# A perceiver layer on one core: TensorE's unread products in the last stage are left out

## The chip, the core and the metric

One core of a Trainium2 chip runs the whole program. The metric is the device time of one execution in microseconds (us). Five engines work side by side, each through its own list of instructions in order: TensorE (PE), VectorE (DVE), ScalarE (ACT), GpSimd (POOL) and SyncE (SP, which issues most DMAs). They wait for each other on semaphores alone.

## What is computed

The input `x` is 32 sequences of 64 rows with 128 columns. Three layers follow each other, each added to `x`:

```
x = x + xattn(layernorm(x), ctx, ctx)     # softmax attention, causal, 16 heads of 8
x = x + attn(layernorm(x))                # linear attention, 128 elu features a head
x = x + ffn(layernorm(x))                 # gated, with 4-bit blocks
...
def fp4_linear(x, w):
    return einsum('bsk,nk->bsn', fp4_quant_dequant(x), fp4_quant_dequant(w))
h = silu(fp4_linear(x, w_gate)) * fp4_linear(x, w_up)     # 352 columns
return fp4_linear(h, w_down)
```

`fp4_quant_dequant` takes blocks of 16 numbers, divides each by a sixth of its largest magnitude, rounds to the grid 0, 0.5, 1, 1.5, 2, 3, 4, 6 and multiplies back.

## The kernel before

The 2,048 rows of `x` are 16 tiles of 128 rows, taken in 8 pairs `p` of two tiles; `t` counts tiles. `x` stays in SBUF (`xall`). Each engine's program is an order written out by hand: calls such as `l_feature(7, 9); f_up(10); l_oT(15)`, in which the prefix names the layer (`x_`, `l_`, `f_`), and the arguments the pair or tile. The three layers of different pairs overlap, so that for most of the run TensorE, VectorE, ScalarE and GpSimd all have work. Only the feed-forward steps of the last tiles, with the last steps of the linear attention, are left at the end.

In that last stage a pair passes through these steps:

- `f_xqT(p)` (line 716): TensorE transposes the quantised rows into the PSUM bank `FA`, ScalarE copies them to `fxT` (line 953).
- `f_gate(t)` and `f_up(t)` (lines 727, 740): two products of 128x352 each. From tile 12 (`ENDS`) on they go to the banks `LF` and `XS`, columns 0 to 1023.
- ScalarE's tanh (`fth`, line 959), VectorE's `f_silu` (line 1228), and the product with `up`, by GpSimd (`f_h`, line 423) or, for tiles 14 and 15, by VectorE (`f_h_last`, line 1234).
- Quantising of `h`: VectorE's `q_scales` (lines 1180, 1185, 1188), GpSimd's division (line 432), ScalarE's Square (`he`, line 974), VectorE's `q_round` (lines 1194, 1197), GpSimd's multiplication back (line 444, `hy`).
- `f_hqT(t)` (line 747): TensorE transposes `hy` in three parts, ScalarE copies them to `hqT` (line 979).
- `f_down(p)` (line 752): six products of 128x128 for a pair, which VectorE's `f_out` (line 1239) adds to `xall`, and SyncE stores. For tiles 14 and 15 each tile has its own `f_down_last(t)`, `f_out_last(t)` (line 1245) and store.

A float32 product stands in the trace as two instructions, so that `f_down(p)` is x12 there; a transpose is one.

The program of TensorE also holds products whose result nobody reads. `busy(bank, n)` (line 768) multiplies `idle`, a tile of zeros in bfloat16, with a column of it spread to 512, `n` times, into the third bank of `LF` (columns 1024 to 1535). `busy_first(n)` (line 773) issues them at ten places of the first stage, 25 in all. `busy_last(n)` (line 777) waits until VectorE has done with all features of the linear attention (`l_p`), and issues them at nine places of the last stage, 28 in all: 1, 3, 2, 2, 3, 2, 8, 5 and 2.

Of the kernel before, what the change touches and what calls it, by code (L numbers as in the profile page):

```python
# [39 lines left out]
PAIRS = T // 2  # L40
# [23 lines left out]
NF = len(FEATURES)  # L64
# [27 lines left out]
def perceiver(nc, x, ctxT, consts, w1, w2, rows, stacked, ffn, out):  # L92
    with ExitStack() as stack:
# [3 lines left out]
        def ps(name, shape, dt=F32):  # L97
            return stack.enter_context(nc.psum_tensor(name, shape, dt))

        sem = {n: stack.enter_context(nc.semaphore(n)) for n in EVENTS}  # L100
# [91 lines left out]
        LF = ps("LF", [P, 3 * 512])  # L192
# [22 lines left out]
        def feature(p, c):  # L215
            which, units, at = (FEATURES if p < LATE else FEATURES_LATE)[c]
            n = 512 * len(units)
            if at == 2:
                return which, units, at, XS[:, 0:n], prob[:, 1, 0:n]
            return which, units, at, LF[:, 1024 * at:1024 * at + n], ebuf[:, 1024 * at:1024 * at + n]  # L220
# [19 lines left out]
        def f_bank(t):  # L240
            return XA if t in FOREIGN else FA

        def gate_bank(t):
            return f_bank(t) if t < ENDS else (LF, XS)[t % 2][:, 0:512]
# [7 lines left out]
        def l_bank(t):  # L252
            return XA if t in AWAY else LA
# [4 lines left out]
        def cols(s):  # L258
            return slice(P * s, P * s + P)
# [235 lines left out]
        def _(pe):  # L495
            held = {}

            def take(bank, event, value):

                if bank in held:  # L500
                    pe.wait_ge(sem[held[bank][0]], held[bank][1])
                held[bank] = (event, value)
# [133 lines left out]
            def l_feature(p, c):  # L636
                which, units, at, banks, _ = feature(p, c)
                if p == 0:
                    pe.wait_ge(sem["pst_made"], 1)
                    pe.wait_ge(sem["ones_made"], 1)  # L640
                for g in sorted(set(u % G if which == "k" else u // 2 for u in units)):
                    pe.wait_ge(sem[f"l_g{g}"], 48 * (p + 1))
                take("XS" if at == 2 else ("LF", at), "l_p", NF * p + c + 1)
                for n, u in enumerate(units):
                    bank = banks[:, 512 * n:512 * n + 512]
                    if which == "k":
                        s, g = u // G, u % G
                        last = pe.matmul(bank, st[:, p % 2, g, 2 * P + P * s:3 * P + P * s], pst[:, g, :, :],  # L648
                                         start=True, stop=True)
                    else:  # L650
                        for i in range(2):
                            h = 2 * u + i
                            last = pe.matmul(bank[:, 2 * P * i:2 * P * i + 2 * P], pst[:, h // CH, h % CH, :],  # L653
                                             st[:, p % 2, h // CH, 0:2 * P], start=True, stop=True)
                last.then_inc(sem["l_f"], 1)
# [19 lines left out]
            def l_oT(t):  # L675
                p, s = t // 2, t % 2
                pe.wait_ge(sem["l_kv"], t + 1)
                pe.wait_ge(sem["l_p"], NF * (p + 1))
                take("XA" if t in AWAY else "LA", "l_oT", t + 1)
                for h in range(H):  # L680
                    j, a = h % CH, h // CH
                    last = pe.matmul(l_bank(t)[32 * j:32 * j + 32, P * a:P * a + P], kv[:, s, h, :], qp[:, h, cols(s)],  # L682
                                     start=True, stop=True)
                last.then_inc(sem["l_oT_psum"], 1)

            def l_o(p):
                pe.wait_ge(sem["l_oT"], 2 * p + 2)
                take("LA", "l_an", p + 1)
                w = CH * EXTRA
                for s in range(2):  # L690
                    for a in range(CH):
                        for b in range(2):
                            at = H * EXTRA * s + w * a
                            last = pe.matmul(LA[half[b], at:at + w], loT[:, s, P * a + S * b:P * a + S * b + S],
                                             pick[:, b, :], start=True, stop=True)
                last.then_inc(sem["l_o_psum"], 1)

            def l_anT(p):
                pe.wait_ge(sem["l_an"], p + 1)
                take("LA", "l_anT", p + 1)  # L700
                for s in range(2):
                    last = pe.transpose(LA[:, cols(s)], lan[:, s, :], ident)
                last.then_inc(sem["l_anT_psum"], 1)

            def l_out(p):
                pe.wait_ge(sem["l_anT"], p + 1)
                take("LA", "l_done", p + 1)
                for s in range(2):
                    last = pe.matmul(LA[:, cols(s)], lanT[:, s, :], LoT, start=True, stop=True)
                last.then_inc(sem["l_out_psum"], 1)  # L710

            def f_xqT(p):
                pe.wait_ge(sem["qx_done"], p + 1)
                take("FA", "f_xqT", p + 1)
                for s in range(2):
                    last = pe.transpose(FA[:, cols(s)], fy[:, cols(s)], ident)
                last.then_inc(sem["f_xqT_psum"], 1)

            def f_gate(t):
                p, s = t // 2, t % 2  # L720
                pe.wait_ge(sem["f_xqT"], p + 1)
                if t == 0:
                    pe.wait_ge(sem["fT_ready"], 3)
                if t >= ENDS:
                    pe.wait_ge(sem["l_p"], NF * PAIRS)
                take(("gate", t % 2) if t >= ENDS else "XA" if t in FOREIGN else "FA", "f_silu", t + 1)
                pe.matmul(gate_bank(t)[:, 0:INNER], fxT[:, s, :], fwT[:, 0, 0:INNER], start=True,
                          stop=True).then_inc(sem["f_gate_psum"], 1)

            def f_up(t):  # L730
                p, s = t // 2, t % 2
                pe.wait_ge(sem["f_xqT"], p + 1)
                bank = ("up", t % 2) if t >= ENDS else "XA" if t in FOREIGN else "FA"
                if t >= ENDS:
                    pe.wait_ge(sem["l_p"], NF * PAIRS)
                if t < COPIED:
                    take(bank, "f_u", t + 1)
                else:
                    take(bank, "f_h_last", t + 1 - COPIED)
                pe.matmul(up_bank(t)[:, 0:INNER], fxT[:, s, :], fwT[:, 1, 0:INNER], start=True,  # L740
                          stop=True).then_inc(sem["f_up_psum"], 1)

            def f_hqT(t):
                pe.wait_ge(sem["qh_done"], t + 1)
                take("XA" if t in FOREIGN else "FA", "f_hqT", t + 1)
                for c in range(CHUNKS):
                    last = pe.transpose(f_bank(t)[:, cols(c)], hy[:, t % 2, cols(c)], ident)
                last.then_inc(sem["f_hqT_psum"], 1)
# [7 lines left out]
            def f_down(p):  # L756
                pe.wait_ge(sem["f_hqT"], 2 * p + 2)
                take("FA" if p < DOWN else "LA", "f_done", p + 1)
                for s in range(2):
                    last = down(s, down_bank(p))  # L760
                last.then_inc(sem["f_out_psum"], 1)
# [6 lines left out]
            def busy(bank, n):  # L768

                for _ in range(n):  # L770
                    pe.matmul(bank, idle[:, :], idle[:, 0:1].to_broadcast([P, 512]), start=True, stop=True)  # L771
# [2 lines left out]
                pe.wait_ge(sem["idle_made"], 1)  # L774
                busy(LF[:, 1024:1536], n)

            def busy_last(n):
                pe.wait_ge(sem["l_p"], NF * PAIRS)
                busy(LF[:, 1024:1536], n)

            def o_bias():
                pe.wait_ge(sem["w2_loaded"], 32)
                take("LA", "bo_made", 1)
# [45 lines left out]
            l_out(5); f_up(9); l_feature(7, 1); l_oT(12); l_feature(7, 2); f_hqT(5); l_oT(13); l_feature(7, 3)  # L829
            f_gate(9); l_feature(7, 4); l_o(6); f_down(2); l_kvT(14); l_feature(7, 5); f_hqT(6); l_kv(14)  # L830
            l_feature(7, 6); f_xqT(5); l_feature(7, 7); l_kvT(15); l_feature(7, 8); f_gate(10); l_kv(15)
            l_feature(7, 9); l_anT(6); f_up(10); l_out(6); l_oT(14); f_up(11); l_oT(15); f_hqT(7); busy_last(1)
            l_o(7); f_gate(11); busy_last(3); l_anT(7); f_xqT(6); l_out(7); f_down(3); f_up(12); f_gate(12)
            f_hqT(8); busy_last(2); f_hqT(9); f_up(13); f_gate(13); f_down(4); busy_last(2); f_hqT(10)
            busy_last(3); f_xqT(7); busy_last(2); f_gate(14); f_up(14); f_hqT(11); f_gate(15); busy_last(8)
            f_hqT(12); f_up(15); f_down(5); f_hqT(13); busy_last(5); f_down(6); f_hqT(14); busy_last(2)
            f_hqT(15); f_down_last(14); f_down_last(15)

        @block.scalar
# [536 lines left out]
```

## Time and profile before

| | |
|---|---|
| median of 3 runs | 260.06 us (257.39 to 260.25) |
| the profiled execution's own time | 259.48 us |
| its span, first to last instruction | 257.5 us |
| outside the span | 2.0 us |
| busy in the span: PE, DVE, ACT, POOL | 91%, 82%, 75%, 66% |
| mean granted clock of TensorE | 0.993 |

All durations below come from the one profiled execution. Times of rows count from the span's start. A busy PE in the profile is a PE with a product under way: a group's time holds the wait for the first result of the array as well as the columns that stream through.

### The profile page before, as it was taken

To read this page: it belongs to the slowest core of one execution; us is meant where nothing else is said; L and a number is where in the kernel's file an instruction comes from. 1 tells how busy PE (TensorE), PEld (TensorE's weight loads), DVE (VectorE), ACT (ScalarE), POOL (GpSimd) and SP (SyncE) were. 2 spreads that over 40 slices of the span, in tenths; PEclk is the share of its full clock that TensorE was granted. 3 is DMA by queue.
4 is the path that set the end of the run, shared out by engine and by line. 5 is a ranking of instruction groups with operands and counts; after the bars stand their busy time and mean duration, and the time that the engine had idled before them with its cause. 6 is when DMAs were issued, how large, how long until landed. Compare 5 with 4: busy or idle time off the path is not lost.

```text
span 257.5 us, 8516 instructions
## 1 busy us (share of the span) xinstructions
PE 234.2 (91%) x3193; PEld 171.2 (66%) x3200; DVE 210.7 (82%) x426; ACT 193.5 (75%) x340; POOL 169.7 (66%) x268
## 2 busy tenths in 40 slices
PE   7798779789999999999999999999998998887884
PEld 3355537566679879766888776777775786554363
DVE  5398944685989498698998988898999899799892
ACT  2388727689988979998997988978699979336421
POOL 5899991996492845667848892045765554878762
PEclk9999979999999999999999999999999999999999
DMA  7920004113140004110120113112003100000001
GB/s 219 404 94 3 1 4 93 33 43 71 43 94 4 3 3 95 31 43 3 43 46 3 42 35 84 33 36 49 23 3 89 37 20 3 4 18 23 0 23 41
DMA packets 8567, 12.48 MB, mean 48 GB/s; under 512 B 1872, under 2 KB 4816, under 8 KB 8400
## 3 DMA queue, kind: packets, MB, share of 16 engines
q1 hardware_dynamic: 8240, 11.62, 16.5%
q8 instruction: 26, 0.43, 0.7%
q10 hardware_dynamic: 288, 0.33, 0.5%
q14 instruction: 13, 0.11, 0.1%
HBM read 4.60 MB, written 1.05 MB: 22 GB/s over the span
## 4 chain that ended last, share of the span: by engine, by line
PE 48%; DVE 16%; issue 11%; ACT 9%; POOL 7%; SPq 4%; DMA 3%; POOLq 0%; DVEq 0%; ACTq 0%
PE XA L588 5%; PE LF L648 5%; PE LA L682 4%; PE LF L653 4%; PE LA L664 3%; PE XS L575 3%; SPq L291 3%; DVE hy L1194 3%; ACT ebuf L924 3%; DVE kp L1137 2%; PE XS L562 2%; PE FA L740 2%; DMA st<-low 2%; PE LA L672 2%; SPq L299 2%
## 5 line engine op out<-in xcount | busy, mean ns | idle before, releaser
L924 ACT ACTIVATE ebuf<-LF 128x1024 f32<-128x1024 f32 (+1 forms) x74 | 61.8, 841 | 7.8 <-PE LF L653 3.6
L1137 DVE SCALAR_TENSOR_TENSOR kp<-ebuf,LF 128x1024 f32<-128x1024 f32 (+1 forms) x38 | 36.9, 981 | 7.7 <-ACT ebuf L924 4.9
L1137 DVE SCALAR_TENSOR_TENSOR qp<-ebuf,LF 128x1024 f32<-128x1024 f32 (+1 forms) x36 | 34.9, 974 | 7.4 <-ACT ebuf L924 6.4
L391 POOL TENSOR_TENSOR kblk<-kT,con 128x512 f32<-128x512 f32 x31 | 32.4, 1066 | 3.5 <-ACT kT L862 3.5
L648 PE MATMUL LF<-pst,st 128*128 128x512 f32 x60 | 25.1, 483 | 1.2 <-DMA st<-low 0.5
L653 PE MATMUL LF<-st,pst 128*128 128x256 f32 x112 | 22.7, 315 | 1.8 <-DVE kp L1137 1.1
L444 POOL TENSOR_TENSOR hy<-hy,hsc 128x352 f32<-128x352 f32 x16 | 12.8, 800 | 14.4 <-DVE hy L1197 13.7
L423 POOL TENSOR_TENSOR fh<-fh,fu 128x352 f32<-128x352 f32 x14 | 13.3, 952 | 10.9 <-ACT fu L965 10.8
L653 PEld LDWEIGHTS LF<-st,pst 128*128 128x128 f32 x112 | 16.1, 189 | 5.7 <-issue 3.1
L432 POOL TENSOR_TENSOR hy<-fh,hsc 128x352 f32<-128x352 f32 x16 | 12.6, 788 | 9.5 <-DVE hsc L1188 8.1
L682 PE MATMUL LA<-qp,kv 128*32 128x128 f32 x512 | 17.3, 275 | 1.0 <-DVE xall L1156 0.8
L682 PEld LDWEIGHTS LA<-qp,kv 128*32 128x32 f32 x512 | 13.1, 109 | 6.6 <-issue 6.2
L664 PE MATMUL LA<-kp,va 128*32 128x128 f32 x512 | 17.3, 276 | 0.0
L588 PEld LDWEIGHTS XA<-vb,probT 128*64 128x64 f32 x512 | 15.6, 138 | 2.0 <-issue 1.2
L588 PE MATMUL XA<-vb,probT 128*64 128x18 f32 x512 | 16.4, 212 | 0.0
L771 PE MATMUL LF<-idle 128*128 128x512 bf16 x46 | 14.3, 423 | 1.2 <-POOL idle L461 1.0
L664 PEld LDWEIGHTS LA<-kp,va 128*32 128x32 f32 x512 | 13.0, 109 | 3.1 <-issue 2.2
L878 ACT ACTIVATE prob<-prob 128x512 f32<-128x512 f32 (+1 forms) x16 | 13.4, 842 | 2.2 <-DVE prob L1097 2.2
L1091 DVE TENSOR_REDUCE xmax<-XS 128x16 f32<-128x512 f32 (+1 forms) x13 | 11.4, 879 | 2.8 <-PE XS L562 2.8
L575 PE MATMUL XS<-con,prob 128*128 128x128 f32 x104 | 13.6, 274 | 0.0
L648 PEld LDWEIGHTS LF<-pst,st 128*128 128x128 f32 x60 | 10.0, 189 | 5.4 <-issue 3.4
L942 ACT ACTIVATE loT<-LA,con 128x512 f32<-128x512 f32 x16 | 11.0, 688 | 3.3 <-PE LA L682 3.3
(196 smaller groups left out, 635.1 us busy)
## 6 DMA issues: line engine op xcount, KB each, us to landing
st<-high SPq DMA_DIRECT2D x64, 64.0 KB, 2.0
st<-low SPq DMA_DIRECT2D x32, 64.0 KB, 2.0
kp<-in_stacked SPq DMA_DIRECT2D x1, 1024.0 KB, 9.3
out<-xall SPq DMA_DIRECT2D x7, 128.0 KB, 1.8
xall<-in_x SPq DMA_DIRECT2D x1, 768.0 KB, 5.9
cT<-in_ctxT SPq DMA_DIRECT2D x1, 768.0 KB, 7.3
wcat<-in_ffn SPq DMA_DIRECT2D x1, 576.0 KB, 10.2
ws<-in_w SPq DMA_DIRECT2D x1, 384.0 KB, 4.0
```

The costliest lines, as they stand in the source:

```text
L391: pool.tensor_tensor(*own_keys(p, s, b), ALU.mult).then_inc(sem["x_kblk"], 1)
L423: pool.tensor_tensor(fh[:, t % 2, :], fh[:, t % 2, :], fu[:, t % 2, :], ALU.mult).then_inc(sem["f_h"], 1)
L575: last = pe.transpose(bank[:, P * hp:P * hp + P], prob[:, t % 2, P * hp:P * hp + P], ident)
L588: last = pe.matmul(XA[half[b], at:at + 2 * EXTRA], probT[:, hp, j, :, :].rearrange("p s q -> p (s q)"), vb[:, p % 2, 2 * s + b, hp, :], st ...
L648: last = pe.matmul(bank, st[:, p % 2, g, 2 * P + P * s:3 * P + P * s], pst[:, g, :, :], start=True, stop=True)
L653: last = pe.matmul(bank[:, 2 * P * i:2 * P * i + 2 * P], pst[:, h // CH, h % CH, :], st[:, p % 2, h // CH, 0:2 * P], start=True, stop=True)
L664: last = pe.matmul(l_bank(t)[32 * j:32 * j + 32, P * a:P * a + P], va[:, p % 2, s, h, :], kp[:, s, h, :], start=True, stop=True)
L682: last = pe.matmul(l_bank(t)[32 * j:32 * j + 32, P * a:P * a + P], kv[:, s, h, :], qp[:, h, cols(s)], start=True, stop=True)
L771: pe.matmul(bank, idle[:, :], idle[:, 0:1].to_broadcast([P, 512]), start=True, stop=True)
L878: act.activation(probs(t), probs(t), ACT.Exp, scale=SCALE).then_inc(sem["x_p"], 1)
L924: act.activation(e, banks, ACT.Exp, scale=1.0 / E).then_inc(sem["l_e"], 1)
L1137: dve.scalar_tensor_tensor(out=dst[:, 512 * units[0]:512 * units[0] + 512 * len(units)], in0=e, scalar=E, in1=banks, op0=ALU.min, op1=ALU. ...
```

## The change

`busy_last` and its nine calls are removed. Every other instruction of every engine stays, in its order; `busy_first` stays too.

```
-            def busy_last(n):
-                pe.wait_ge(sem["l_p"], NF * PAIRS)
-                busy(LF[:, 1024:1536], n)
...
-            f_hqT(8); busy_last(2); f_hqT(9); f_up(13); f_gate(13); f_down(4); busy_last(2); f_hqT(10)
-            busy_last(3); f_xqT(7); busy_last(2); f_gate(14); f_up(14); f_hqT(11); f_gate(15); busy_last(8)
-            f_hqT(12); f_up(15); f_down(5); f_hqT(13); busy_last(5); f_down(6); f_hqT(14); busy_last(2)
...
+            f_hqT(8); f_hqT(9); f_up(13); f_gate(13); f_down(4); f_hqT(10)
+            f_xqT(7); f_gate(14); f_up(14); f_hqT(11); f_gate(15)
+            f_hqT(12); f_up(15); f_down(5); f_hqT(13); f_down(6); f_hqT(14)
```

The order of TensorE's instructions, before against after, from `f_gate(14)` to the end (`-` stands before, `+` after; L771 are the unread products, L747 the transposes of `hy`, L752 the last product):

```order
 L727 MATMUL LF<-fwT,fxT 128x352
 L740 MATMUL LF<-fwT,fxT 128x352
 L747 MATMUL FA<-con,hy 128x128 x3
 L727 MATMUL XS<-fwT,fxT 128x352
-L771 MATMUL LF<-idle 128x512 x8
 L747 MATMUL FA<-con,hy 128x128 x3
 L740 MATMUL XS<-fwT,fxT 128x352
 L752 MATMUL LA<-dwT,hqT 128x128 x6
 L747 MATMUL XA<-con,hy 128x128 x3
-L771 MATMUL LF<-idle 128x512 x5
 L752 MATMUL LA<-dwT,hqT 128x128 x6
```

Nothing has moved: where eight and five unread products stood, the next real step follows at once.

## Rows read from the trace of the kernel before

**Rows 1.** The page: TensorE's granted clock in 40 slices of the span, in tenths.
```profile
PEclk9999979999999999999999999999999999999999
```
**Rows 2.** Busy times from 222 us to the end: all instructions, then line 771 alone (PE, PEld).
```profile
222.00:257.50 35.50, 27.03 (x196) 17.76 (x191) 27.49 (x65) 12.64 (x29) 24.21 (x38) 1.00 0.07 19
```
```profile
222.00:257.50 35.50, 6.74 (x25) 2.75 (x28) 1.00 0.07 19
```
**Rows 3.** The chain that ended last: start, us, engine and line.
```profile
248.76 0.28 DVE xall L1239
...
250.72 0.93 POOL hy L444
...
253.11 0.55 PE XA L747 x3
...
254.33 0.92 PE XA L752 x6
...
255.27 0.29 DVE xall L1245
```
**Rows 4.** Timeline of PE, last stage: start, us, instruction, count, [idle before it, releaser].
```profile
224.60 0.86 PE L727 MATMUL FA<-fwT,fxT 128*128 128x352 f32 x2
...
227.00 0.41 PE L702 MATMUL LA<-con,lan 128*128 128x128 f32 x2 [0.89 <-DVE lan L1148]
...
228.49 1.50 PE L752 MATMUL FA<-dwT,hqT 128*128 128x128 f32 x12
...
236.22 0.52 PE L747 MATMUL FA<-con,hy 128*128 128x128 f32 x3 [0.36 <-DVE xall L1239]
...
238.35 0.44 PE L716 MATMUL FA<-con,fy 128*128 128x128 f32 x2 [0.97 <-POOL fy L444]
...
239.26 0.86 PE L727 MATMUL LF<-fwT,fxT 128*128 128x352 f32 x2
...
241.49 0.76 PE L727 MATMUL XS<-fwT,fxT 128*128 128x352 f32 x2
242.09 1.90 PE L771 MATMUL LF<-idle 128*128 128x512 bf16 x8
245.01 0.55 PE L747 MATMUL FA<-con,hy 128*128 128x128 f32 x3 [1.02 <-POOL hy L444]
245.39 0.76 PE L740 MATMUL XS<-fwT,fxT 128*128 128x352 f32 x2
245.99 1.50 PE L752 MATMUL LA<-dwT,hqT 128*128 128x128 f32 x12
247.32 0.49 PE L747 MATMUL XA<-con,hy 128*128 128x128 f32 x3
...
249.50 1.60 PE L752 MATMUL LA<-dwT,hqT 128*128 128x128 f32 x12 [0.60 <-ACT hqT L979]
```
**Rows 5.** Timeline of DVE and ACT in the last stage.
```profile
230.03 0.42 DVE L1239 TENSOR_TENSOR xall<-FA,xall 128x256 f32<-128x256 f32 x1
...
243.11 0.50 ACT L974 ACTIVATE he<-hy 128x352 bf16<-128x352 f32 x1
...
244.37 0.97 DVE L1194 SCALAR_TENSOR_TENSOR hy<-he,hy 128x352 f32<-128x352 bf16 x1
```
**Rows 6.** Around 33 us: timeline of PE, then all engines' busy times with PEclk third from right.
```profile
30.65 0.61 PE L562 MATMUL XS<-kblk,qT 64*32 64x256 f32 x16
33.48 0.69 PE L613 MATMUL FA<-con,ln 128*128 128x128 f32 x2 [2.22 <-POOL ln L356]
```
```profile
33.20:36.70 3.50, 3.22 (x27) 1.02 (x28) 0.13 (x1) 0.75 (x2) 3.42 (x3) 0.51 0.02 5
```
**Rows 7.** One transpose from 33.2 to 36.6 us, then over the run: ns min/median/max.
```profile
L613 PE MATMUL FA<-con,ln x2: 421/448/476, 33.5 to 33.8; 128*128 128x128 f32 x2
```
```profile
L716 PE MATMUL FA<-con,fy x16: 270/273/331, 99.4 to 238.5; 128*128 128x128 f32 x16
```
**Rows 8.** Timeline of PE at the start: the first eight unread products.
```profile
0.98 3.60 PE L771 MATMUL LF<-idle 128*128 128x512 bf16 x8 [0.98 <-POOL idle L461]
```

More of the change, by code:

```diff
@@ L831, in _ @@
             l_feature(7, 6); f_xqT(5); l_feature(7, 7); l_kvT(15); l_feature(7, 8); f_gate(10); l_kv(15)
-            l_feature(7, 9); l_anT(6); f_up(10); l_out(6); l_oT(14); f_up(11); l_oT(15); f_hqT(7); busy_last(1)
-            l_o(7); f_gate(11); busy_last(3); l_anT(7); f_xqT(6); l_out(7); f_down(3); f_up(12); f_gate(12)
-            f_hqT(8); busy_last(2); f_hqT(9); f_up(13); f_gate(13); f_down(4); busy_last(2); f_hqT(10)
-            busy_last(3); f_xqT(7); busy_last(2); f_gate(14); f_up(14); f_hqT(11); f_gate(15); busy_last(8)
-            f_hqT(12); f_up(15); f_down(5); f_hqT(13); busy_last(5); f_down(6); f_hqT(14); busy_last(2)
+            l_feature(7, 9); l_anT(6); f_up(10); l_out(6); l_oT(14); f_up(11); l_oT(15); f_hqT(7)
+            l_o(7); f_gate(11); l_anT(7); f_xqT(6); l_out(7); f_down(3); f_up(12); f_gate(12)
+            f_hqT(8); f_hqT(9); f_up(13); f_gate(13); f_down(4); f_hqT(10)
+            f_xqT(7); f_gate(14); f_up(14); f_hqT(11); f_gate(15)
+            f_hqT(12); f_up(15); f_down(5); f_hqT(13); f_down(6); f_hqT(14)
             f_hqT(15); f_down_last(14); f_down_last(15)
```

## The prediction

> **What bounds the kernel now.** I read the views in this order: the page's clock, the busy times of the last stage, the chain that ended last, PE's timeline, and then the one place where the clock fell.
>
> The change touches only what comes after 222 us. There PE is busy for 27.0 of 35.5 us, VectorE for 27.5, GpSimd for 24.2. Of PE's 27.0 us the unread products make 6.7; 25 of the 28 have a record as products, and all 28 have one as weight loads [rows 2]. So PE's real work in this stage is 20.3 us, and PE doesn't bound it. The chain says the same. From 222 us on it runs over VectorE and GpSimd, passes `f_out(5)` on VectorE at 248.8, and touches PE for the last 2.1 us only: `f_hqT(15)` at 253.11, `f_down_last(14)`, and `f_down_last(15)` at 254.33, ending at 255.25 [rows 3]. An unread product is nowhere in it.
>
> The clock of PE is 9 tenths or more in every slice but one, the sixth [rows 1]. There it fell at 33.2 us and was at 0.51 of full speed until 36.7 [rows 6], which is the lower of its two levels, 1.2 GHz instead of 2.4. Ahead of the fall PE had ended its products at 31.26 (30.65 + 0.61) and stood idle for 2.22 us, waiting for GpSimd, until 33.48; the clock fell within that idle time. Afterwards PE was busy for 3.22 of 3.50 us, and the clock came back [rows 6].
>
> **What the change removes directly.** 28 products and their loads, 6.7 us of PE's time. None of it holds back a real step. Behind the group of eight (242.09 to 243.99) the next step starts at 245.01, after 1.02 us of idle time, released by GpSimd; `f_xqT(7)` at 238.35 has 0.97 idle ahead of it, `f_down(6)` at 249.50 has 0.60, `l_anT(7)` at 227.00 has 0.89 [rows 4]. Of the nine groups none ends later than the release of the step behind it. One wait for `l_p` goes at each place, but it was met before the first of them. Direct gain: 0.0 us. A gain of more than zero from the products alone would need one of these idle times to be missing.
>
> **What the change removes indirectly.** PE is what the chip's clock gate looks at, and the unread products fill its pauses. Without them the pauses are (end of the last real product to the start of the next one) [rows 4]:
> - 225.46 to 227.00: 1.5 us;
> - 236.74 to 238.35: 1.6 us, with only the 0.52 us of `f_hqT(10)` (236.22) ahead of it, which had waited itself;
> - 242.25 (241.49 + 0.76) to 245.01: 2.8 us;
> - 247.81 (247.32 + 0.49) to 249.50: 1.7 us.
>
> The pause of 2.22 us at 31 us was followed by the fall; the third of these is longer, and the second lies in the emptiest stretch of real work. I take it as likely that the clock falls at one of these two, some time between 237 and 245 us.
>
> The Trainium skill, "TensorE: Matmul & The Clock Gate", Part 1, section "What's actually happening", says that the gate's default state is the throttled one and that activity releases it. By that rule the products that nobody reads do work after all, and leaving them out would cost time, not save it; if only the rows on waits counted, the sum would be 0.0. The trace agrees with the rule at one place, the fall to 0.51 in a pause and the return under load.
>
> **What a low clock costs a group.** A transpose takes 448 ns at the low clock against 273 at the high [rows 7]: +0.18 us for the first of a group. The following ones come twice as far apart: eight unread products took 3.60 us at the start of the run and 1.90 at 242.09 [rows 8, 4]; take away the one product's own time (0.63 and 0.38, estimates by the same +0.2) and seven steps remain of 0.42 and 0.22 us. That the clock was low at the very start is read from this doubling, since the page has no clock event there. So:
> - `f_hqT` (3): 0.55 becomes about 0.95; the next group starts 0.72 instead of 0.38 behind its start.
> - `f_gate` or `f_up` (2 of 352 columns): 0.76 becomes 1.25; the next starts 1.17 instead of 0.60 later.
> - `f_down` (12): 1.50 is 0.27 + 11 x 0.11; it becomes 0.45 + 11 x 0.22 = 2.87.
>
> **The sum, for a clock that falls by 245 us.** Up to 245 little is late. If the fall comes by 238.35 already, the five groups up to `f_gate(15)` double: `f_xqT(7)` adds 0.25, `f_gate(14)` (239.26) and `f_up(14)` 0.57 each, `f_hqT(11)` 0.34, and some 0.6 of it falls into the waits between them. `f_gate(15)` starts about 1.1 us after its 241.49 and takes 0.5 more, so it ends about 1.6 late. ScalarE's Square of tile 13 behind it (243.11 to 243.61) has until 244.46, where VectorE is free for it (the row at 244.37 with the 0.09 by which records overlap) [rows 5]. It has 0.85 us to spare, so VectorE is 0.7 us late at most. If the fall comes after 242.25, it is 0.0.
>
> From 245.01 PE works through `f_hqT(12)`, `f_up(15)`, `f_down(5)` without a pause. At the low clock `f_down(5)` starts at 245.01 + 0.72 + 1.17 = 246.90 and ends at 249.77 instead of 247.49 [rows 4]. VectorE's `f_out(5)` wanted it at 248.76 [rows 3]. It is late by 1.0 us, and this takes the place of the 0.7 above rather than adding to it, since VectorE waits for the later of the two. Everything behind `f_out(5)` on VectorE, `q_round(14)` and `q_round(15)`, moves by that. But PE was busy all the time from 245.01 on, and after such a stretch (3.2 us in rows 6) the clock came back. If it does so at about 248.4, seven of the twelve instructions are done and five take 0.11 each: `f_down(5)` ends at about 249.1, 0.35 us late. `f_hqT(13)`, which starts behind it instead of at 247.32, pushes `f_down(6)` from 249.50 to about 250.6. That ends at 252.2, ahead of `f_hqT(14)`, which waits for GpSimd: the multiplication back of tile 14 ended at 251.65 before [rows 3], and with VectorE 1 us late it ends at about 252.7. No cost.
>
> So the term is +0.35 to +1.0 us, or 0.7 where the early fall decides. I take +0.8, nearer to the upper end, as two of the three ways lead to 0.7 or more. If the clock is back by 251 us, the last three groups run as before.
>
> Against the profiled execution's own 259.48 us (span 257.5 and 2.0 around it) this makes 260.3. The median of the runs shown, 260.06, is 0.6 above that execution, so what will be measured is forecast at 260.06 + 0.8 = 260.9 us. Its own range is 259 to 262, since runs of the kernel before differ by 2.9 us among themselves (257.39 to 260.25). About 2%, 5.2 us, is what a measurement can tell from no change: this would be none.
>
> **The rivals.**
>
> *The clock is low where PE is on the path (+2 to +2.8).* Two places are open to it. (a) At the end: if the clock is still or again low after 251, `f_down(6)` takes 2.87 us and holds up `f_hqT(14)` and `f_hqT(15)`. The last chain on PE from 253.11 to 255.25 (2.1 us) nearly doubles, and `f_down_last(15)` would end at about 258.0, 2.8 later. (b) In the pause at 225.46: then `f_down(3)` (228.49) starts 0.6 late, takes 2.87, and ends at 231.97; VectorE's `f_out(3)` stands at 230.03 [rows 5], with no idle time behind it for three us: +2.0. For it: three pauses of 1.5 to 1.7 us, and behind 247.81 only the 1.60 us of `f_down(6)` as real work for more than three us. Against it: in (b) PE has 1.5 us of pause only, less than the 2.2 before the fall seen. Time: 262.1 to 262.9, middle 262.5.
>
> *The clock doesn't fall (0.0).* For it: only one fall is seen, and shorter pauses than 2.2 us left the clock at 1.00, the 1.02 at 244 among them. Against it: the pause of 2.8 us. Time: 260.1.
>
> *PE becomes the bound (+6, slower by over 2%).* If the clock falls at 225 and doesn't hold at the high level again, PE's real 20.3 us [rows 2] become 20.3 x 1.85 (between 448/273 = 1.64 of a single instruction and the 2 of the steps) = 37.6, where 33.3 us were available (222 to 255.3): +4.3, and a further 1 to 2.5 for waits that PE can't fill: about 266. It decides only if the clock is low for nearly the whole stage. Against it: a PE that is the bound is busy, and after 3.2 busy us the clock came back [rows 6].
>
> *Something is freed (-1).* A filler might delay a real step in a way the rows don't show, or VectorE and ScalarE may read PSUM faster while PE writes less. Nothing in the rows speaks for it; the idle times above speak against it. Time: 259.
>
> **How the numbers follow.** Forecast (+0.8): 0.42. Low clock on the path (+2.4): 0.28. No fall (0.0): 0.17. PE the bound (+6): 0.08. Freed (-1): 0.05. The predicted time is 260.9. The low end of the range, 258.5, takes in most of "no fall" with the spread of the runs (a median can land near 258.5); the high end, 264.2, takes in the second case with 1.3 on top. Faster by over 2%: 0.02; slower by over 2%: 0.08, the case of PE as the bound; within 2%: 0.90.
>
> **What would show it.** In the changed kernel's profile PEclk should fall below 9 tenths in a slice between 237 and 250 us and be back in the last slices. There `f_hqT(12)` should be about 0.95 us instead of 0.55, `f_down(5)` 2 to 2.9 instead of 1.50, and VectorE should show a wait for PE at line 1239. All groups before 225 should be as they were. The forecast is wrong in its first step if PEclk stays at 9 throughout; in its second if the groups at low clock don't double; in its third if the last products, 253 to 255 us, run at the low clock; and its zero for the direct part is wrong if a real step starts earlier than before against its releaser.

## The result, and the profile after

| | before | changed |
|---|---|---|
| median of 20 runs | 259.50 us (257.38 to 261.67) | 261.55 us (259.12 to 262.92) |
| ratio | | 1.0095, 95% interval 1.0071 to 1.0119 |
| span of the profiled execution | 257.5 us | 258.9 us |
| its mean granted clock | 0.993 | 0.974 |

By the ratio the changed kernel is 0.9% slower: 2.5 us, between 1.8 and 3.1 by the interval. Executions more than 1.5% above the fastest of their kernel count as slow and are left out of this ratio and those below: here the three of the kernel before at 261.60 to 261.67 us, and none of the changed one. Over all 20 executions the medians differ by 2.05 us and the means by 1.95. So the change costs 2.0 to 2.5 us: less than 2%, and more than nothing. The time is inside the range given; the forecast term of +0.8 us was too small by a factor of two and a half to three.

The page of the changed kernel, clock in 40 slices:

```profile
PEclk9999999599999999999999999999999999999869
```

Two falls stand here. The one in the eighth slice is in code that the change doesn't touch; the kernel before had its own in the sixth [rows 1]. The prediction had left everything before 225 us as it was. The other, in the last slices, is the change's. The same stage as in [rows 2], all instructions, with PEclk third from the right:

```profile
222.00:258.90 36.90, 23.82 (x175) 17.38 (x165) 27.80 (x65) 12.90 (x30) 24.41 (x38) 0.91 0.06 19
```

All 6.7 us of unread products are gone, and yet PE's busy time fell by 3.2 us only, from 27.0 to 23.8. The real work has grown. The 20.3 us that the prediction gave it before are too few, since a row's time overlaps with the next one's (241.49 + 0.76 = 242.25, and the unread products start at 242.09 [rows 4]), and 27.03 - 6.74 takes the overlap off the real work. PE's other rows alone cover 21.3 us before, so the growth is 2.5 us. The four groups that ran at the low clock, shown below, grew by 0.35, 0.62, 1.27 and 0.36 us, 2.6 together. In steps of one microsecond (busy PE, PEld, DVE, ACT, POOL, then PEclk):

```profile
243.00:244.00 1.00, 0.00 (x0) 0.00 (x0) 0.97 (x3) 0.66 (x2) 0.66 (x2) 1.00 0.00 0
244.00:245.00 1.00, 0.00 (x0) 0.00 (x0) 1.00 (x3) 0.00 (x0) 0.78 (x2) 0.54 0.00 0
245.00:246.00 1.00, 0.94 (x4) 0.94 (x5) 0.97 (x3) 0.00 (x0) 0.54 (x2) 0.50 0.00 0
...
250.00:251.00 1.00, 0.42 (x3) 0.08 (x1) 0.97 (x3) 0.78 (x2) 0.51 (x1) 0.55 0.00 0
251.00:252.00 1.00, 1.00 (x9) 1.00 (x10) 0.82 (x2) 0.50 (x1) 0.92 (x3) 1.00 0.46 131
```

The clock fell at 244.1 us, inside the pause, and was back at 250.9. PE's timeline in that stage answers to [rows 4]:

```profile
241.55 0.76 PE L727 MATMUL XS<-fwT,fxT 128*128 128x352 f32 x2
245.06 0.90 PE L747 MATMUL FA<-con,hy 128*128 128x128 f32 x3 [2.75 <-POOL hy L444]
245.76 1.38 PE L740 MATMUL XS<-fwT,fxT 128*128 128x352 f32 x2
246.93 2.77 PE L752 MATMUL LA<-dwT,hqT 128*128 128x128 f32 x12
249.49 0.85 PE L747 MATMUL XA<-con,hy 128*128 128x128 f32 x3
250.92 1.60 PE L752 MATMUL LA<-dwT,hqT 128*128 128x128 f32 x12 [0.58 <-ACT hqT L975]
253.06 0.55 PE L747 MATMUL FA<-con,hy 128*128 128x128 f32 x3 [0.53 <-POOL hy L444]
254.46 0.55 PE L747 MATMUL XA<-con,hy 128*128 128x128 f32 x3 [0.85 <-POOL hy L444]
```

Where eight unread products stood there is a pause of 2.75 us. `f_hqT(12)` still starts when GpSimd releases it, at 245.06, but takes 0.90 instead of 0.55 us; `f_up(15)` takes 1.38 instead of 0.76, `f_down(5)` 2.77 instead of 1.50, `f_hqT(13)` 0.85 instead of 0.49. The line numbers of ScalarE and VectorE are 4 lower than before. VectorE and GpSimd show who waited for it:

```profile
249.74 0.42 DVE L1235 TENSOR_TENSOR xall<-LA,xall 128x256 f32<-128x256 f32 x1 [0.88 <-PE LA L752]
...
256.62 0.29 DVE L1241 TENSOR_TENSOR xall<-XA,xall 128x128 f32<-128x128 f32 x1 [0.62 <-PE XA L752]
```
```profile
250.49 0.78 POOL L432 TENSOR_TENSOR hy<-fh,hsc 128x352 f32<-128x352 f32 x1 [2.28 <-PE XA L747]
```

VectorE waited 0.88 us for `f_down(5)`, where the forecast had up to 1.0. The second row was not in the forecast. GpSimd's division of tile 15 writes the half of `hy` that `f_hqT(13)` reads, so it waits for that transpose, 2.28 us; in the kernel before this row waited for VectorE alone, 0.68 us. It is this row that the chain that ended last passes:

```profile
247.14 2.56 PE LA L752 x12
249.70 0.65 PE XA L747 x3
...
250.49 0.78 POOL hy L432
251.27 0.54 POOL hsc L437
...
251.88 1.11 POOL hy L444
```

One measure serves for all runs below. **The tail** is the time from the start of VectorE's first reduce into `fsc` behind 220 us (pair 6) to the start of the last addition. It leaves out whatever happened in the first stage:

```profile
223.18 0.42 DVE L1180 TENSOR_REDUCE fsc<-fn 128x16 f32<-128x256 f32 x1 [0.99 <-POOL fn L356]
```
```profile
223.24 0.42 DVE L1176 TENSOR_REDUCE fsc<-fn 128x16 f32<-128x256 f32 x1 [0.98 <-POOL fn L356]
```

The first row is of the kernel before, the second of the changed one. For the changed kernel the tail is 256.62 - 223.24 = 33.38 us, for the one before 255.27 [rows 3] - 223.18 = 32.09 us. So in the executions profiled the change costs 1.29 us, about half of what the twenty executions of each show.

### The profile page after: what moved, and what is told of

It is laid out like the page before. It is cut to its first block, busy times and chain, and to the rows that moved or that the text cites. A ratio compares the mean times of both kernels' runs of the same rounds, so it can differ in the third digit from the quotient of the medians.

```text
span 258.9 us, 8467 instructions
## 1 busy us (share of the span) xinstructions
PE 231.9 (90%) x3172; PEld 172.3 (67%) x3172; DVE 211.0 (82%) x426; ACT 193.7 (75%) x340; POOL 169.5 (65%) x268
## 4 chain that ended last, share of the span: by engine, by line
PE 55%; DVE 13%; issue 10%; POOL 8%; ACT 7%; SPq 3%; DMA 2%; POOLq 0%; DVEq 0%; ACTq 0%
PE LF L648 5%; PE XA L588 5%; PE LF L653 5%; PE LA L664 4%; PE LA L682 4%; PE XS L575 3%; PE XS L562 2%; PE FA L740 2%; PE FA L752 2%; DVE hy L1190 2%; PE LA L672 2%; SPq L291 2%; PE FA L727 2%; DVE kp L1133 2%; POOL hy L444 2%
## 5 line engine op out<-in xcount | busy, mean ns | idle before, releaser
L1133 DVE SCALAR_TENSOR_TENSOR kp<-ebuf,LF 128x1024 f32<-128x1024 f32 (+1 forms) x38 | 36.9, 982 | 8.7 <-ACT ebuf L920 5.5
L648 PE MATMUL LF<-pst,st 128*128 128x512 f32 x60 | 26.0, 503 | 1.4 <-DMA st<-low 0.8
L648 PEld LDWEIGHTS LF<-pst,st 128*128 128x128 f32 x60 | 10.6, 200 | 5.4 <-issue 3.3
L880 ACT ACTIVATE probT<-XS 128x1024 f32<-128x1024 f32 x13 | 13.5, 1035 | 0.0
```

The source lines that it names most:

```text
L880: act.activation(probT[:, :, :, t % 2, :], scores(t).rearrange("p (h j q) -> p h j q", h=HP, j=4), ACT.Copy).then_inc(sem["x_pT"], 1)
L1133: dve.scalar_tensor_tensor(out=dst[:, 512 * units[0]:512 * units[0] + 512 * len(units)], in0=e, scalar=E, in1=banks, op0=ALU.min, op1=ALU. ...
```

## The experiments

All ratios are to the kernel before, run on the same chip beside it. The clock is the mean granted clock that each execution reports; a fall lowers it by 0.007 or a multiple. Each execution has its own falls, so the kernels were compared over 12 executions each (6 for the one of the changed order), and the profiles, one for each kernel, show what a fall at one place costs.

**The variation before any change.** 110 executions of the kernel before came with these runs. The 36 at a mean clock of 1.0 took 257.4 to 258.2 us, the 65 at 0.993 took 258.4 to 260.5, the four at 0.987 259.5 to 259.7, the five at 0.980 took 261.5 to 261.9. So most of the spread of this kernel goes with the clock.

**1. keep8: only the eight products of the long pause are back.**
```
-            f_xqT(7); f_gate(14); f_up(14); f_hqT(11); f_gate(15)
+            f_xqT(7); f_gate(14); f_up(14); f_hqT(11); f_gate(15); busy_last(8)
```


> The changed kernel with the eight products of the 242 us pause put back, the other twenty left out. My theory: the clock of TensorE falls in the pause behind f_gate(15), 2.75 us long without them, and only there does it cost anything; the fillers at the eight other places were worth nothing. Then this kernel is level with the one before (259.5 us, within 0.5), PEclk is full at 244 to 250 us, f_down(5) takes 1.5 us again. Rival 1: the pauses at 236.8 and 247.8 us, 1.6 us each, now bring the clock down in their place: some runs 1 to 3 us above the kernel before, PEclk low in a later or earlier slice. Rival 2: the cost has nothing to do with the clock: no change from 261.5 us.

Measured: ratio 1.0049 (1.0015 to 1.0083), median 259.96 us; clocks of 0.993 down to 0.979 in 11 of 12 executions. Its profile happened to have no fall in the last stage, and its tail is 255.64 - 223.56 = 32.08 us:

```profile
242.47 1.90 PE L771 MATMUL LF<-idle 128*128 128x512 bf16 x8
245.39 0.55 PE L747 MATMUL FA<-con,hy 128*128 128x128 f32 x3 [1.01 <-POOL hy L444]
...
249.87 1.60 PE L752 MATMUL LA<-dwT,hqT 128*128 128x128 f32 x12 [1.68 <-ACT hqT L979]
```

Two things follow. With twenty products gone and the clock up, the tail is the same to 0.01 us, so the unread products hold nothing back: the direct part of the change is 0.0. And the eight alone don't restore the time: the interval lies above 1. My first theory, that only the long pause costs, doesn't hold; where these executions had their falls, the one profile doesn't show.

**2. drop8: only the eight are left out.**
```
-            f_xqT(7); busy_last(2); f_gate(14); f_up(14); f_hqT(11); f_gate(15); busy_last(8)
+            f_xqT(7); busy_last(2); f_gate(14); f_up(14); f_hqT(11); f_gate(15)
```


> The kernel before with only the eight products of the 242 us pause left out, the other twenty kept. My theory: this alone gives the whole loss, 1.3 us in the run shown, as the changed kernel has: about 261.2 us, with the clock low from about 244 to 250 us in some or all runs. Rival 1: a clock fall needs the thinned stretch from 235 on as well; with twenty fillers around it the pause alone doesn't do it, and the time is 259.5 us.

Measured: ratio 1.0013 (0.9977 to 1.0049), median 258.88. The whole loss was expected here, 261.2, and it didn't come. No execution was at 1.0. Its profile has the fall 0.5 us later than the changed kernel's, at 244.6, and the clock was back at 248.0:

```profile
245.68 1.38 PE L740 MATMUL XS<-fwT,fxT 128*128 128x352 f32 x2
246.86 2.07 PE L752 MATMUL LA<-dwT,hqT 128*128 128x128 f32 x12
248.76 0.49 PE L747 MATMUL XA<-con,hy 128*128 128x128 f32 x3
```
```profile
249.40 1.06 POOL L432 TENSOR_TENSOR hy<-fh,hsc 128x352 f32<-128x352 f32 x1 [1.27 <-PE XA L747]
```

Tail 255.81 - 223.16 = 32.65 us: +0.56. So the same pause brings the clock down, and costs 0.56 us with the clock low for 3.4 us here, 1.29 with 6.8 us there. Here too `f_out(5)` is late by 0.30 us only; it is GpSimd's wait for `f_hqT(13)`, 1.27 us, that makes 0.56 of it.

**3. mid1: one product in the middle of the pause, nothing else.**
```
+            def busy_middle(n):
+                pe.wait_ge(sem["qh_t"], 13)
+                busy(LF[:, 1024:1536], n)
...
+            ... f_gate(15); busy_middle(1)
```


> The changed kernel with one single unread product in the 2.75 us pause, released when VectorE has done the first step of q_round(12), about 243.5 us, so that two pauses of 1.2 and 1.1 us are left. If the clock looks for an unbroken pause, one product of 0.38 us is enough: no fall at 244 us, 259.5 us as before. If it looks at how much was done, the fall stays and so does the time, about 261.5 us. I lean to the second, at 2 to 1.

Measured: ratio 1.0071 (1.0039 to 1.0102), between the two answers. It doesn't tell them apart. Its profile is worth more: the clock fell at two other places, at 225.7 and 239.3 us, each within 1.5 us after a long pause had ended (the ones ahead of `l_anT(7)` and `f_xqT(7)`).

```profile
225.99 1.20 PE L709 MATMUL LA<-ws,lanT 128*128 128x128 f32 x4
226.97 2.52 PE L752 MATMUL FA<-dwT,hqT 128*128 128x128 f32 x12
...
239.59 1.38 PE L740 MATMUL LF<-fwT,fxT 128*128 128x352 f32 x2
240.77 0.84 PE L747 MATMUL FA<-con,hy 128*128 128x128 f32 x3
241.41 1.38 PE L727 MATMUL XS<-fwT,fxT 128*128 128x352 f32 x2
```
```profile
229.53 0.42 DVE L1239 TENSOR_TENSOR xall<-FA,xall 128x256 f32<-128x256 f32 x1 [1.01 <-PE FA L752]
```

`f_out(3)` comes 229.53 - 221.20 = 8.33 us behind the start of the tail, where it came after 230.03 - 223.18 = 6.85 us before [rows 5]: +1.48. The whole tail is 254.78 - 221.20 = 33.58, +1.49. The first fall costs all of it, the second 0.0. In the pause with the one product the clock stayed up, just after the low stretch had ended at 242.7; one execution doesn't decide the question.

**4. four: products at the four long pauses only (3, 3, 8 and 5).** The groups of 1, 2, 2, 2 and 2 are left out.
```
-            f_hqT(8); busy_last(2); f_hqT(9); f_up(13); f_gate(13); f_down(4); busy_last(2); f_hqT(10)
-            busy_last(3); f_xqT(7); busy_last(2); f_gate(14); f_up(14); f_hqT(11); f_gate(15); busy_last(8)
+            f_hqT(8); f_hqT(9); f_up(13); f_gate(13); f_down(4); f_hqT(10)
+            busy_last(3); f_xqT(7); f_gate(14); f_up(14); f_hqT(11); f_gate(15); busy_last(8)
```


> The kernel before with unread products at the four long pauses only: 3 at 225.5 us, 3 at 236.7, 8 at 242.3 and 5 at 247.8; the nine at the five other places (1, 2, 2, 2, 2) are left out. My theory, changed by the runs so far: each long pause brings the clock down in some of the executions, and what counts is that all four are filled. Then this is level with the kernel before, ratio 0.998 to 1.002, with no fall between 222 us and the end. Rival: the sum of the activity counts and the small groups carry their share: 1.002 to 1.005, falls remain in the tail.

Measured: ratio 1.0009 (0.9974 to 1.0045), median 259.35; four executions at 1.0, eight lower, against 11 of 29 of the kernel before. Its profile has no fall in the tail (32.08 us). No loss is seen from leaving nine of the 28 products out, but the interval reaches 1.0045, so the rival (1.002 to 1.005) isn't excluded.

**5. double: every group of the last stage twice as long.**
```
             def busy_last(n):
...
-                busy(LF[:, 1024:1536], n)
+                busy(LF[:, 1024:1536], 2 * n)
```


> The kernel before with twice as many unread products in each of the nine groups of the last stage (56 instead of 28). It prices the products where they don't fit their pause. Sixteen take 3.6 us and start at 242.1, so f_hqT(12) starts 0.7 us late at 245.7 and f_down(5) ends at 248.2, still ahead of the 248.76 at which VectorE wants it; ten behind f_hqT(13) take 2.3 us from 247.9, so f_down(6) starts 0.7 late, ends at 251.8, and delays f_hqT(14) by 0.1 us; four behind f_hqT(14) end at 253.1, as f_hqT(15) starts. My theory says 0.0 to 0.4 us on the tail in the profile, ratio 0.999 to 1.003. If unread products held real steps back already in the kernel before, this would be 1 to 2 us slower.

Measured: ratio 0.9982 (0.9951 to 1.0013); tail 255.59 - 223.51 = 32.08 us.

```profile
242.64 3.43 PE L771 MATMUL LF<-idle 128*128 128x512 bf16 x15
245.91 0.49 PE L747 MATMUL FA<-con,hy 128*128 128x128 f32 x3
...
248.50 2.34 PE L771 MATMUL LF<-idle 128*128 128x512 bf16 x10
250.67 1.50 PE L752 MATMUL LA<-dwT,hqT 128*128 128x128 f32 x12
```

`f_hqT(12)` and `f_down(6)` now start without any idle time ahead of them, 0.6 and 0.8 us late against the start of the tail, and the end doesn't move. The stage has that much slack on TensorE at full clock.

**6. hqT13first: the two waits of the changed kernel are moved out of the way.**
```
-            f_hqT(12); f_up(15); f_down(5); f_hqT(13); f_down(6); f_hqT(14)
+            f_hqT(12); f_up(15); f_hqT(13); f_down(5); f_down(6); f_hqT(14)
...
-            q_scales(15, "qh"); f_out(5); q_round(14, "qh"); q_round(15, "qh"); f_out(6); f_out_last(14)
+            q_scales(15, "qh"); q_round(14, "qh"); f_out(5); q_round(15, "qh"); f_out(6); f_out_last(14)
```


> The changed kernel with f_hqT(13) ahead of f_down(5) on TensorE and f_out(5) behind q_round(14) on VectorE. In the profile of the changed kernel GpSimd's division of tile 15 waited 2.28 us for f_hqT(13), a step that my prediction left out; f_out(5) was late by 0.98. If these two edges carry the 1.3 us that the fall at 244 us cost, then with the order changed a fall at 244 us costs 0.5 us or less: tail (from the fsc reduce of pair 6 to the last addition) 32.1 to 32.6 us instead of 33.4, ratio to before 1.003 to 1.007 instead of 1.0095, the rest coming from falls at other places. Rival: the order itself costs, since f_down(5) then starts after hy of tile 13 is there, 247.0 instead of 246.0; the ratio stays at 1.009 or more.

Measured: ratio 1.0107 (1.0060 to 1.0153). By its time the order helps nothing: 1.003 to 1.007 was expected, and what came is the rival's 1.009 or more. Its profile had a fall at 245.1, back at 248.6, the same kind as in drop8, and there the order did what it should:

```profile
247.53 0.90 PE L747 MATMUL XA<-con,hy 128*128 128x128 f32 x3
248.22 1.67 PE L752 MATMUL LA<-dwT,hqT 128*128 128x128 f32 x12
```
```profile
249.53 1.00 POOL L432 TENSOR_TENSOR hy<-fh,hsc 128x352 f32<-128x352 f32 x1 [0.73 <-DVE hsc L1184]
```

The division of tile 15 waits for VectorE again, not for PE, and the tail is 256.02 - 223.83 = 32.19 us, +0.10 instead of drop8's +0.56. So in this one profile the two edges carry the cost of a short fall in the long pause. The executions on the whole are no faster (three of six at a clock of 0.961, 262.2 to 262.4 us), and no profile shows why: other falls, longer ones, or a price of the order itself, which was never run with the clock up.

**7. The first stage: early8, early11, early10.** These put unread products into the kernel before, at two places of the first stage, and keep the 28 of the last.
```
-            x_scores(4); l_inT(0); x_scores(5); l_qk(0); x_o(1); x_probT(4); l_v(0); x_inT(3); x_probT(5)
+            x_scores(4); busy_first(8); l_inT(0); x_scores(5); l_qk(0); x_o(1); x_probT(4); l_v(0); x_inT(3); x_probT(5)
...
-            x_onT(1); busy_first(2); x_out(1); l_feature(0, 0); x_o(2); l_feature(0, 1); l_inT(1)
+            x_onT(1); busy_first(2); x_out(1); l_feature(0, 0); x_o(2); l_feature(0, 1); l_inT(1); busy(LA[:, :], 3)
```
early8 has the first line only, early11 both, early10 both with 2 in place of 3.

> The kernel before with eight more unread products, between x_scores(4) and l_inT(0), in the pause at 31 us in which the clock fell in the profile of before. If a fall of the clock costs time on a path through TensorE there too, this is faster than before by 1 to 2 us: 257.5 to 258.5, with the clock full through the first 40 us; the runs of before at 257.4 to 257.8 would be those without the early fall. Rival: the fall at 31 us is off the path (VectorE and GpSimd set the early stage) and the time is level at 259.5, or the eight delay l_inT(0) and it is slower by up to 0.5 us.

> The kernel before with unread products at two more places of the first stage: 8 between x_scores(4) and l_inT(0), and 3 (into the bank LA, unused there) behind l_inT(1), where the profile of the changed kernel had a fall at 46 us behind 64 tiny products. If these two are where most of the early falls come from, most executions run at a clock of 1.0 and take 257.4 to 258.2 us, as those of before at 1.0 do: ratio 0.993 to 0.996, faster than both kernels. Rival: a fall just moves to another spot, ratio 0.998 to 1.002, or the three delay l_feature(0, 2) and cost 0.3 us.

> early11 with two instead of three products behind l_inT(1). In early11's profile the third ended just as l_feature(0, 2) started, and its runs at clock 1.0 lie some 0.4 us above those of before at 1.0. If the third cost that, the median is 258.0 and the ratio to before 0.994 to 0.997, the fastest version so far. If two are too few, falls at 46 us come back in some runs and the ratio is 0.998 to 1.0.

Measured: early8 0.9998 (0.9967 to 1.0029), 2 of 12 executions at 1.0. early11 0.9977 (0.9951 to 1.0004), median 258.41. early10 0.9979 (0.9955 to 1.0002), median 258.01, 257.4 to 258.7. Of early11 and early10 all 24 executions were at 1.0 or 0.999, so the first place alone is not enough and the two together end the early falls; the second alone was not run. All three came out slower against the kernel before than expected: level in place of 1 to 2 us faster, and 0.998 in place of 0.993 to 0.996 and 0.994 to 0.997. early10's intervals still touch 1; its worst execution is 3.1 us better than the worst of the kernel before beside it (261.77). The third product may cost 0.4 us (258.41 against 258.01, medians from different chips); the ratios don't show it. early10 and early11 are level, and the best versions found.

**8. early11_after, early11_drop8, early10_after: the change without early falls.** early11 and early10 with the last stage of the changed kernel or of drop8.

> early11 with the change: the eleven early unread products kept, all 28 of the last stage left out. early11 ran 12 of 12 times without a fall of the clock, 257.7 to 259.3 us, so here every fall is one of the last stage, and early luck is out of the comparison. My theory: no execution gets through the last stage without a fall (mean clock 0.993 to 0.974 in every run), and the median is 1.3 to 2.3 us above early11's 258.4: 259.7 to 260.7. Rival: the 2 us between the changed kernel and the one before are partly early falls by chance; then this is within 1 us of early11, and some runs are at 1.0.

> early11 with only the eight products of the 242 us pause left out. In one profile (drop8) this pause brought the clock down for 3.4 us and cost 0.56 us on the tail. My theory: a fall in all or nearly all runs (clock 0.993 or less), 0.4 to 1.3 us above early11: 258.8 to 259.7. Rival: other groups around it keep the clock up in half of the runs, and the median is within 0.3 of early11.

> early10 with all 28 unread products of the last stage left out. It asks again what early11_after answered against my expectation: with the early falls gone the change cost 0.1 us in the median and 0.5 in the mean, not 1.3 to 2.3. If that was no chance, this is again 0.3 to 0.9 us above early10 in the mean, most runs have one short fall of the clock (mean clock 0.993) at 258.0 to 258.6 us and a few have more at 259.5 to 261.6: ratio to before 1.000 to 1.004. If early11_after was lucky, most runs lie at 0.987 or lower and the ratio is 1.005 or more.

Measured: early11_after 1.0009 (0.9977 to 1.0042), median 258.45, mean 258.99 against 258.44 of early11. early11_drop8 0.9993 (0.9970 to 1.0016), median 258.40, ten of twelve executions at 0.993 or lower, tail +0.41 in its profile. early10_after 1.0034 (0.9999 to 1.0070), median 259.55, mean 259.87 against 258.02 of early10. The two on early11 missed their expected medians (259.7 to 260.7 and 258.8 to 259.7) on the low side; early10_after lies between its two answers by the ratio, and above both by the mean. None of the 24 executions without the last stage's products was at 1.0, while all 24 with them were at 1.0 or 0.999: this is the clearest result of the study. The price is not so clear. early11_after came out 0.6 us above its twin in the mean and early10_after 1.9. But twins ran on different chips, and by their ratios to the kernel before the differences are 0.8 and 1.4 us, with intervals of 0.3% about each ratio: they agree within the noise. The middle of either pair of numbers is 1.1 to 1.2 us. The rival of early11_after foretold such a time, within 1 us of early11, though not its other half, runs at 1.0. With the first stage quiet the change thus costs about half of the 2.0 to 2.5 us. Two profiles show how far one fall can differ from another. In both the clock fell at the same place, 243.0 and 242.9. In early11_after it was back 3.4 us later, tail 254.25 - 221.71 = 32.54, +0.45. In early10_after it stayed low for 10.2 us:

```profile
245.48 2.77 PE L752 MATMUL LA<-dwT,hqT 128*128 128x128 f32 x12
248.04 0.85 PE L747 MATMUL XA<-con,hy 128*128 128x128 f32 x3
249.47 2.93 PE L752 MATMUL LA<-dwT,hqT 128*128 128x128 f32 x12 [0.58 <-ACT hqT L975]
252.19 0.85 PE L747 MATMUL FA<-con,hy 128*128 128x128 f32 x3
```

Here `f_down(6)` runs at the low clock too and holds up `f_hqT(14)`, the second half of what the prediction called rival (a). Tail 255.32 - 221.78 = 33.54, +1.45.

**All profiles together** (us; the tail's start and length, and when the clock was low):

| | low in the first stage | tail starts | low in the tail | tail |
|---|---|---|---|---|
| before | 33.2 to 36.6 | 223.18 | no | 32.09 |
| changed | 46.1 to 52.9 | 223.24 | 244.1 to 250.9 | 33.38 |
| keep8 | 33.2 to 36.6 | 223.56 | no | 32.08 |
| drop8 | 33.0 to 36.4 | 223.16 | 244.6 to 248.0 | 32.65 |
| double | 34.2 to 37.6 | 223.51 | no | 32.08 |
| hqT13first | 33.5 to 36.9 | 223.83 | 245.1 to 248.6 | 32.19 |
| mid1 | no | 221.20 | 225.7 to 229.1, 239.3 to 242.7 | 33.58 |
| four | no | 221.72 | no | 32.08 |
| early8 | no | 221.74 | no | 32.09 |
| early11 | no | 221.88 | no | 32.08 |
| early10 | no | 221.58 | no | 32.07 |
| early11_after | no | 221.71 | 243.0 to 246.4 | 32.54 |
| early11_drop8 | no | 221.60 | 242.8 to 246.2 | 32.50 |
| early10_after | no | 221.78 | 242.9 to 253.1 | 33.54 |

The seven tails without a fall are the same to 0.02 us, whatever was added or left out. And a fall in the first stage costs more than any of those in the last: the tail starts at 223.2 to 223.8 us with one and at 221.2 to 221.9 without, 1.8 us apart in the mean. early8 had asked just this; its ratio could not answer, since ten of its twelve executions still fell below 1.0.

## Why the prediction was right or wrong

**Right: the direct part is 0.0.** keep8 (-20 products, tail 32.08) and double (+28, tail 32.08) against 32.09. No profile shows all 28 left out and the clock up to the end; in drop8 and the changed kernel, where the eight are gone, `f_hqT(12)` starts 21.83 and 21.82 us behind the start of the tail, as before (21.83).

**Right: the clock falls in the pause behind `f_gate(15)`, and PE's groups grow by what two rows of the first stage said.** `f_down(5)` was put at 246.90 to 249.77 and ran from 246.93 to 249.70. `f_hqT` was put at 0.95 and took 0.90, `f_up` at 1.25 and took 1.38. The Trainium skill's rule ("TensorE: Matmul & The Clock Gate", Part 1, "What's actually happening"), that activity releases the throttle, is what the runs show at both ends: products that nobody reads keep the clock at 2.4 GHz, and their absence lets it fall to 1.2. With the first stage quiet, the 24 executions that had all of them reported a clock of 0.999 or 1.0, the 24 that lacked those of the last stage 0.974 to 0.993. One fall, at 46.1 us with PE busy by the rows, stays unexplained (last section).

**Wrong: the size of the forecast term, +0.8 us.** The measured difference is 2.0 to 2.5. Two steps of the prediction were off, and a third thing it did not weigh.

- "`f_hqT(13)` ... pushes `f_down(6)` ... No cost." I followed `f_hqT(13)` forward on TensorE only. GpSimd's division of tile 15 waits for it as well, since `hy` has two halves, and that wait (2.28 us) set the end. `f_out(5)` was late by 1.00 us in the changed kernel and by 0.30 in drop8, as the sum had it (1.0 with the clock low throughout, 0.35 with the clock back at 248.4); with the division the tails are 1.29 and 0.56 longer. hqT13first shows it from the other side: with both edges moved, 0.10, where early11_after with a fall as long at the same place has 0.45.
- "I take it as likely that the clock falls at one of these two." The falls were treated as one event at one place, and the fall at 225 us as a rival with a chance of its own. They can come together: keep8, in which the long pause is filled, is still 0.5% slower, and mid1 has two falls in one execution, the first of them at 225.7, priced at +2.0 and measured at 1.49.
- The first stage. Its falls cost 1.8 us each and stand in the executions of both kernels, so the prediction let them cancel. They may not quite: with the first stage quiet the change costs about 1.1 to 1.2 us, and about as much again is in the 2.0 to 2.5 without a profile that shows where. By the ratios it is 1.1 (about 0.3 to 1.9, an estimate from the two pairs) against 2.5 (1.8 to 3.1); the two ranges just touch, so part of the gap may be noise.

The absolute forecast came nearer than its term by luck: 260.9 against a median of 261.55. It stood on 260.06, the median of three executions, which is 0.56 above that of twenty, and this hid part of what the term lacked.

The price of an early fall, up to +0.7 us for one by 238.35, was not put to the test: mid1's came one group later, at 239.3, and cost 0.0. The prediction's 20.3 us of real work on PE is 21.3; PE still doesn't bound the stage, and only the rival "PE the bound" computes with it.

**The rivals.** "Low clock on the path" at +2 to +2.8 was the nearer number to the 2.0 to 2.5 measured, but by luck in part: its places (a) and (b) were both seen, in one profile each, and the tails there are 1.45 and 1.49 longer, in (a) with the cost of `f_down(5)` inside. "No fall" is out: all six profiles without the eight products in the long pause and with nothing in their place have a fall there. "PE the bound" didn't happen; the slowest execution was 262.9 us. "Something is freed" is out by keep8.

**What stays open.** The profiles of kernels with the last stage of the changed one (or with mid1's one product in it) price their falls at 0.45 to 1.49 us, the 20 executions at 2.0 to 2.5. No changed execution was above a clock of 0.987, while 11 of the 24 with the first stage quiet were at 0.992 or 0.993; so first-stage falls may belong to the rest, and why they should come more often, or cost more, with the change is not shown. The slowest five of the 20 ran at clocks of 0.961 to 0.967 and took 262.8 to 262.9 us, more low time than any profile here shows (0.974). A fall in the first stage with two costly ones in the last (1.8, and 1.49 at 225 us and 1.29 at 244 us) would come near them, some 262.3 us from the 257.7 of an execution without a fall, but none was caught. Whether an unbroken pause or the little work around it makes the clock fall was asked once, by mid1, without an answer.

## What to carry to other kernels

Before unread work is taken out of an engine with a gated clock, look at the pauses that it fills, not at the waits that it causes; here 28 products in the pauses, and 28 more, cost nothing, and the real products behind a pause paid for their absence. Price a slow group by everyone who waits for it: besides the next step on its engine, the engine that wants to overwrite the buffer it reads. And when the executions of a kernel spread by more than 1%, sort them by granted clock first, and take several profiles: here that led to two places of the first stage that no step of the prediction had asked about, and where a fall costs 1.8 us.

## What the runs showed of the hardware that was not expected

The clock also fell without a long pause. In the profile of the changed kernel it fell at 46.1 us, and by the rows PE had been busy nearly throughout:

```profile
42.77 2.05 PE L588 MATMUL XA<-vb,probT 128*64 128x18 f32 x64
44.75 0.50 PE L648 MATMUL LF<-pst,st 128*128 128x512 f32 x1
45.61 0.44 PE L613 MATMUL FA<-con,ln 128*128 128x128 f32 x2 [0.36 <-POOL ln L356]
```

Ahead of it stood 64 products of 18 columns, busy in the trace for 2.05 us, and pauses of 0.36 and less. And the moment isn't tied to the program: the first falls in the profiles of kernels that are alike up to there came at 33.0 to 34.2 us, at 46.1, at 225.7 (mid1) or not at all (four).
